# Delta-rule kernel: rows of log decays from memory, spread by a transfer and masked by GpSimd

### What does this kernel compute?

```python
g = -jnp.exp(A_log) * jax.nn.softplus(a + dt_bias)
def step(S, inp):
    qt, kt, vt, gt, bt = inp
    S = S * jnp.exp(gt)[..., None, None]
    v_old = jnp.einsum('bhk,bhkv->bhv', kt, S)
    delta = (vt - v_old) * bt[..., None]
    S = S + jnp.einsum('bhk,bhv->bhkv', kt, delta)
    ot = jnp.einsum('bhk,bhkv->bhv', qt, S)
    return (S, ot)
```

### What was edited?

The rows of G are turned once at the start (transposes instead of products with a three-part split), scaled by -1 from -G, and written to a tensor in memory, with 512 values (four units) for each step and a row of zeros at the end. In each step the sync engine's queue reads the row of the next step into `Gm` on all 128 partitions at once, GpSimd masks it with one affine select, and ScalarE's exponentials read `Gm` instead of the PSUM bank. `sum_decays`, the selection matrix and the bf16 rows are gone. The transposition of the gated output, which uses the same PSUM bank, no longer waits for the exponentials.

```diff
-        Sel = sb("Sel", [P, H + 2, P], BF16)
-        GT = sb("GT", [P, NC, B * P], BF16)
+        Gm = sb("Gm", [P, U, P])
...
+        A_g = nc.dram_tensor("dr_g", (SLOTS + 1, U * P), F32, kind="Internal").ap()
...
+                sp.wait_ge(rows_cleared, 1)
+                sp.dma_start(A_g[SLOTS:SLOTS + 1, :], zeros[0:1].rearrange("p u n -> p (u n)")).then_inc(g_stored, 16)
+                sp.wait_ge(rows_set, 4)
+                rows = A_g[0:SLOTS, :].rearrange("(q c) (b hh n) -> hh q (c b) n", c=NC, b=B, hh=2)
+                for hh in range(2):
+                    sp.dma_start(rows[hh], Grows[hh::2]).then_inc(g_stored, 16)
+                sp.wait_ge(g_stored, 48)
...
-                nc.gpsimd.memset(GT[:], 0.0).then_inc(rows_cleared, 1)
...
-                pe.wait_ge(split_steps, 6)
+                pe.wait_ge(G_neg, 1)
                 for t in range(NC * B):
-                    last = nc.tensor.matmul(bank[4 + t // 4][0:3 * H, (t % 4) * P:(t % 4 + 1) * P],
-                                            G3[:, t, :, :].rearrange("p a h -> p (a h)"), ident[:], start=True, stop=True)
+                    last = nc.tensor.transpose(bank[4 + t // 4][0:H, (t % 4) * P:(t % 4 + 1) * P], nG[:, t, :], ident[:])
...
+                def decays_from_memory(s):
+                    sp.wait_ge(exp_ready.sem, exp_ready.before(s))
+                    settled()
+                    sp.dma_start(Gm[:].rearrange("p u n -> p (u n)"),
+                                 A_g[ds(s + 1, 1), :].rearrange("a n -> (a n)").partition_broadcast(P)).then_inc(decay_in.sem, 16)
...
                         if more or c < NC - 1:
                             blocks_from_memory(s)
+                            decays_from_memory(s + 1)
...
+                def mask_decays(s):
+                    pool.wait_ge(decay_in.sem, decay_in.after(s))
+                    settled()
+                    nc.gpsimd.affine_select(out=Gm[:], in_=Gm[:], compare_op=ALU.is_ge, fill=NEG, base=0,
+                                            pattern=[[0, U], [1, P]], channel_multiplier=-1).then_inc(decay_ready.sem, 1)
...
                             base_case(s, 1, BLK // 2)
+                            mask_decays(s)
                             norms(s)
...
-                        last = nc.scalar.activation(Ex[:, u, :], bank[7][:, u * P:(u + 1) * P], ACT.Exp,
+                        last = nc.scalar.activation(Ex[:, u, :], Gm[:, u, :], ACT.Exp,
                                                     bias=vecF[:, 1, u:u + 1])
...
-                def sum_decays(s, c, hp):
-                    pe.wait_ge(k_copied.sem, k_copied.after(s))
-                    nc.tensor.matmul(bank[7][:], ident16[:], causal16[:], start=True, stop=False, skip_group_check=True)
-                    for hh in range(2):
-                        last = nc.tensor.matmul(bank[7][:].rearrange("p (b h n) -> p b h n", b=B, h=2)[:, :, hh, :],
-                                                Sel[:, ds(2 * hp + hh, 1), :].rearrange("p a n -> p (a n)"),
-                                                GT[:, (c + 1) % NC, :].rearrange("p (b n) -> p b n", b=B),
-                                                start=False, stop=True, skip_group_check=True)
-                    last.then_inc(decay_ready.sem, 1)
...
-                def turn_z(s, exps):
-                    pe.wait_ge(exp_ready.sem, exps)
+                def turn_z(s, copied):
+                    pe.wait_ge(k_copied.sem, copied)
```

More of the change, by code:

```diff
@@ L408, in delta_rule @@
         spread_done = sem("spread_done")
-        split_steps = sem("split_steps")
+        g_stored = sem("g_stored")
         G_turned = sem("G_turned")
-        sel_steps = sem("sel_steps")
         rows_cleared = sem("rows_cleared")
         rows_set = sem("rows_set")
+        A_g = nc.dram_tensor("dr_g", (SLOTS + 1, U * P), F32, kind="Internal").ap()
         with ExitStack() as ctx1, nc.Block() as block:
@@ L429, in delta_rule @@
             beta = sb1("beta", [P, NC * B, H])
[L430 to L433, removed]
+            Grows = sb1("Grows", [H, NC * B, P])
             @block.sync
@@ L494, in _ @@
                 act.wait_ge(G_turned, 1)
-                act.wait_ge(rows_cleared, 1)
                 for n in range(4):
-                    nc.scalar.activation(GT[0:3 * H, 2 * n:2 * n + 2, :].rearrange("p c n -> p (c n)"), bank[4 + n][0:3 * H, :],
-                                         ACT.Copy).then_inc(rows_set, 1)
+                    nc.scalar.activation(Grows[:, 4 * n:4 * n + 4, :].rearrange("p t n -> p (t n)"), bank[4 + n][0:H, :],
+                                         ACT.Copy, scale=-1.0).then_inc(rows_set, 1)
             @block.vector
             def _(dve):
[L502 to L507, removed]
                 dve.wait_ge(ab_ready, 1)
@@ L531, in _ @@
                 nc.vector.tensor_scalar(nG[:], running, -1.0, None, ALU.mult).then_inc(G_neg, 1)
[L533 to L542, removed]
                 dve.wait_ge(G_exp, 2)
@@ L559, in _ @@
                 dve.wait_ge(G_neg, 1)
-                dve.wait_ge(rows_cleared, 2)
+                dve.wait_ge(rows_cleared, 1)
                 spread(vecF_all[:, :SLOTS, 0, :], beta)
@@ L639, in delta_rule @@
         kq_ready = per_slot("kq_ready", 2, -1)
+        decay_in = per_slot("decay_in", 16, -1)
         decay_ready = per_slot("decay_ready", 1, -1)
@@ L801, in _ @@
                     load_out(0, w)
+                decays_from_memory(-1)
                 am_to_memory(-1, -1)
                 blocks_from_memory(-1)
+                decays_from_memory(0)
                 with rounds(sp, HP // 2 - 1) as qq:
@@ L910, in _ @@
                 squares(-1, -1)
+                mask_decays(-1)
                 norms(-1)
@@ L1409, in _ @@
                 sum_squares(-1)
-                sum_decays(-1, -1, 0)
                 turn_v(-1)
@@ L1432, in _ @@
                             multiply_at(s, c, 4)
-                            sum_decays(s, c, q + 1 if c == NC - 1 else q)
                             turn_v(s)
@@ L1440, in _ @@
                             multiply_tx(s, c, 5)
-                            turn_z(s, exp_ready.after(s))
+                            turn_z(s, k_copied.after(s))
                             project(s, c, 4, side(par, c, 2), next_W)
@@ L1457, in _ @@
                             multiply_tx(s, c, l)
-                    turn_z(s, exp_ready.before(SLOTS))
+                    turn_z(s, k_copied.before(SLOTS))
                     output(s, 1)
```

### What does the profiler show before the change?

The page is one execution under the profiler, slowest core; times in us unless marked ns, Lnnn a source line. Parts: engine busy times, 40 slices in busy tenths (PEclk is TensorE's granted clock), DMA queues, the critical chain, the costliest instruction groups (busy, mean ns, idle before and its releaser), DMA issues. The chain is left out here.

```text
span 2805.7 us, 57475 instructions
## 1 busy us (share of the span) xinstructions
PE 2571.3 (92%) x17114; PEld 1894.7 (68%) x17179; DVE 1732.8 (62%) x4207; ACT 1465.2 (52%) x4184; POOL 1035.2 (37%) x3036
## 2 busy tenths in 40 slices
PE   3799999999999999999999969995888886999998
PEld 3688888888888888888888835553333333565554
DVE  3577777777777777777777634543677764454442
ACT  1577777777777777777777611121455551111111
POOL 2366666666666666666666511101000000000000
PEclk8899999999999999999999969997799998999999
DMA  1221121211211212112111130000223313322322
GB/s 39 52 51 47 48 51 40 51 47 39 51 47 48 51 40 51 47 40 51 47 40 40 36 113 1 0 1 12 46 50 53 55 28 101 53 44 29 59 44 40
DMA packets 295944, 124.95 MB, mean 45 GB/s; under 512 B 120944, under 2 KB 290544, under 8 KB 295632
## 3 DMA queue, kind: packets, MB, share of 16 engines
q1 hardware_dynamic: 295632, 121.22, 19.9%
HBM read 80.46 MB, written 23.72 MB: 37 GB/s over the span
## 5 line engine op out<-in xcount | busy, mean ns | idle before, releaser
L1103 DVE SCALAR_TENSOR_TENSOR dr_conv<-PS,dr_cw,dr_conv 128x256 f32<-128x256 f32 x1185 | 570.5, 482 | 243.4 <-ACT dr_conv L947 213.1
L1243 PE MATMUL PS<-Xc,dr_Wp 128*128 128x262 f32 x1584 | 439.8, 400 | 17.0 <-DMA dr_cw<-in_conv_w 12.3
L1243 PEld LDWEIGHTS PS<-Xc,dr_Wp 128*128 128x128 f32 x1584 | 271.9, 191 | 52.3 <-DMA dr_cw<-in_conv_w 12.6
L947 ACT ACTIVATE dr_conv<-PS,dr_cw 128x256 f32<-128x256 f32 x395 | 191.7, 485 | 184.5 <-PE PS L1243 184.5
L853 POOL TENSOR_TENSOR dr_Db<-dr_Db,dr_Dm 32x14 f32<-32x14 f32 (+6 forms) x896 | 231.5, 258 | 71.1 <-POOL dr_Dm L849 0.5
L849 POOL TENSOR_TENSOR dr_Dm<-dr_Db 32x14 f32<-32x14 f32 (+6 forms) x896 | 226.1, 252 | 84.8 <-DMA dr_Db<-dr_am 24.5
L319 POOL TENSOR_TENSOR n_rstd<-n_rstd,half 128x4 f32<-128x4 f32 x16 | 16.9, 1056 | 647.0 <-DVE n_rstd L278 647.0
L2098 ACT ACTIVATE at_PT<-PS 128x512 f32<-128x512 f32 (+3 forms) x384 | 170.0, 489 | 122.5 <-PE PS L2015 100.6
L2117 DVE TENSOR_REDUCE at_mx<-PS 128x1 f32<-128x128 f32 (+7 forms) x256 | 181.0, 751 | 83.6 <-PE PS L1988 81.9
L2365 PE MATMUL PS<-XT,ex_W 128*128 128x512 f32 x512 | 230.8, 593 | 0.0
L2423 ACT ACTIVATE do_sg<-PS 128x512 f32<-128x512 f32 x80 | 47.7, 596 | 317.8 <-PE PS L2365 317.8
(11 more groups left out here) (266 smaller groups left out, 5908.0 us busy)
## 6 DMA issues: line engine op xcount, KB each, us to landing
dr_am<-dr_AM SPq DMA_DIRECT2D x64, 256.0 KB, 2.3
dr_Tm<-dr_t SPq DMA_DIRECT2D x64, 256.0 KB, 2.9
dr_Xm<-dr_x SPq DMA_DIRECT2D x64, 256.0 KB, 3.4
do_cwB<-do_cw_rows SPq DMA_DIRECT2D x64, 256.0 KB, 8.5
dr_Wp<-in_L_W_qkv SPq DMA_DIRECT2D x96, 64.0 KB, 1.9
at_qs<-at_QP SPq DMA_DIRECT2D x96, 64.0 KB
at_ks<-at_QP SPq DMA_DIRECT2D x96, 64.0 KB
ex_W<-in_w SPq DMA_DIRECT2D x16, 256.0 KB, 5.3
```

The source lines that it names most:

```text
L947: nc.scalar.activation(conv[:, kind, hh::2, :], bank[i % 2][:, 0:B * CW].rearrange("p (b n) -> p b n", b=B)[:, :, 0:P], ACT.Copy, scale=cw ...
L1103: ins = nc.vector.scalar_tensor_tensor(out, src[:, :, j:j + P], cw[:, w, hh, kind, j:j + 1], out, ALU.mult, ALU.add)
L1243: last = nc.tensor.matmul(bank[i % 2][:, 0:B * CW].rearrange("p (b n) -> p b n", b=B), Wp[:, w, k, kind, hh, :], Xc[:, (c + 2) % NC, k, :, ...
```

### What were the times without the change?

| | us |
|---|---|
| median time of three runs | 2806.93 |
| profiled execution's own time | 2807.5 |
| span of its trace | 2805.7 |
| stretch of the 64 steps, 97 to 1594 us of the span | 1497.0 |
| TensorE busy in that stretch | 1479.68 |
| VectorE / ScalarE / GpSimd busy in that stretch | 1071.49 / 1112.95 / 910.88 |
| one affine select of GpSimd over 128x512 (L866), mean | 0.63 |
| granted TensorE clock in that stretch, share of full | 1.00 |

### What was predicted before the run?

The prediction took the chain beside TensorE, through VectorE's level 5 copy, to bind: 6 to 16 us gained, against 6 to 12 us for exponentials and about 1 us of setup, gave 2803 us, between 2790 and 2816.

### Did it help?

About level: a run takes 0.38% more time than it did.

The changed kernel takes 2817.29 us (median of six runs, 2813.07 to 2820.38) against 2806.57 us for the kernel before (six runs, 2806.11 to 2808.21). The ratio is 1.0038, with a 95% interval of 1.0026 to 1.005: slower by 10.7 us.

A forecast was written before the change was run, and what follows sets the result against it.

The forecast's parts named there:

- the chain beside TensorE: ScalarE's exponentials, level 4 copies and first tap, then VectorE's taps and level 5 copy, which TensorE's level 5 products need.
- TensorE's 0.43 us a step: What `sum_decays` holds of TensorE in each of 64 steps, 27 us in all; most expected not to reach the end.
- The slack there: At level 5, VectorE's copy was taken to come just in time, with perhaps 0.1 to 0.25 us to spare.
- exponentials from SBUF are slower: On the chain said to bind then: 0.1 to 0.19 us more a step, 6 to 12 us in all.
- the gain is capped by that slack: At level 5 TensorE comes 0.43 us earlier and waits for the copy, so the gain was put at 6 to 16 us.
- the sum: Over the steps: a gain of 6 to 16 us against 6 to 12 us for the exponentials' new source.
- the two terms: Level 5 slack gained, 0.1 to 0.25 us a step, against slower exponentials, 0.1 to 0.19 us a step.
- the mask should cost nothing: On GpSimd just before `norms`: an affine select of 0.63 us was to fit into 0.78 us of idle time.
- The setup: Ahead of the steps: it loses the split and gains a store and its wait, about 1 us net.

### Why was the prediction wrong?

The prediction was 2803 us with a range of 2790 to 2816 us; the kernel took 2817.29 us. Its reading of the chain beside TensorE was right, but it took idle time of GpSimd for free, and it missed two things at other places.

**Right: most of TensorE's 0.43 us a step would not reach the end, since TensorE would wait for VectorE's level 5 copy.** In the kernel after it waits for that copy in 63 steps, 22.6 us in all, a wait that the kernel before did not have. The slack there was forecast at 0.1 to 0.25 us; the copy ended 0.15 us ahead of the products in the kernel before and 0.01 us after.

**Right: exponentials from SBUF are slower.** Four took 1.28 us in place of 1.14, 0.14 us a step; 0.1 to 0.19 had been forecast. They took the slack back almost whole: from the first exponential to the level 5 products it was 4.15 us and is 4.13.

**Wrong without harm: that the gain is capped by that slack.** The undisturbed steps give 5.3 us back in the trace, inside what the sum allowed (from 6 us lost to 10 us gained), but that agreement is luck. By the two terms they would have gained about 0.02 us a step. They gained 0.15, because a wait of 0.20 us at another place went: TensorE's output products had waited for a copy of ScalarE, 10.6 us in all, and wait 1.5 us now. The forecast did not look there.

**Wrong, and the main cause: "the mask should cost nothing", because its 0.63 us fits into the 0.78 us that GpSimd idled just before its power in the norms.** That idle time was not free. It was the reserve from which GpSimd made up for blocks of the inverse that came late from memory. GpSimd works on the blocks, sends them out, and only then can the next ones be loaded, so a delay goes round from step to step until some gap takes it up. Before the change, blocks 1.54 us late were made up within two steps. After it, GpSimd had no gap left in such steps, and ScalarE and VectorE waited for it by up to 1.0 and 2.2 us. That the mask is to blame was shown both ways. The mask alone, put into the kernel before on a tile that nobody reads, made it slower by a ratio of 1.0018 (1.0007 to 1.0029), 4 to 5 us. With the mask made by VectorE in place of GpSimd, the changed kernel took 2808.18 us, 1.0008 (0.9998 to 1.0018) of the kernel before, where the change stands at 1.0038 (1.0026 to 1.005), so most of the loss goes with the mask. The rival, that the added transfer delays everything, fell: the kernel before with the transfer alone took 2807.27 us, a ratio of 1.0004 (0.9994 to 1.0014).

**Missing from the sum: three stands of TensorE where it turns back to the head of its loop.** In the profiled execution they cost 8.8 us against the kernel before, which had none. With the three products put back there was no stand although the transfer was there, and with 51 tiny matmuls once ahead of an unchanged loop there was none either (the turns cost 1.7 us, and the kernel took 2812.62 us, 1.0028 of the kernel before, 1.0018 to 1.0038). So they hang on the place of the loop in TensorE's program; the transfer does not make them, nor the shorter loop by itself. What TensorE waited for is seen in the packets that bring in instructions: in the three stands of the changed kernel it began 1.77 to 1.80 us after the end of one, which had begun 2.9 us ahead; in the kernel before that packet began 4.7 to 5.1 us ahead, and nothing waited. The Trainium skill, "Runtime: NRT & Kernel Launch", section "Instruction fetch mechanics", says that a taken branch to instructions that are not in the engine's window makes the engine fetch them before it goes on. The three stands (1.50, 1.47 and 1.49 us) agree with that; the kernel before has a packet at the same branch and no stand, because it came in time. Why the packet begins later in the changed kernel is not shown beyond that the loop's place decides it.

**The setup, forecast at about 1 us more, did not lengthen.** The first state update of the steps came at 113.91 us of the span, 115.04 before.

**What stays open.** How much of the 10.7 us the stands make in the median. In the traces they are worth about as much as the slower steps, but the kernels with fewer stands were not faster by an amount clear of noise: with the mask on VectorE the ratio was 1.0008 (0.9998 to 1.0018), and with short padding matmuls in TensorE's loop besides, which took two thirds of the loss at the turns away, 1.0014 (1.0004 to 1.0023). Only one execution of each kernel was traced, while the executions of the changed kernel lie 7 us apart and those with the mask on VectorE 11 us, so a share read from one trace need not hold for the median. In the traces the slower steps were more where the stands were gone (+11.88 us against +8.60 with the 51 matmuls ahead). That a stand gives late blocks time to come in would fit, but was only argued. Nor is it shown why some slower steps stay with the mask on VectorE. VectorE waited there for the transfer of the rows, 6.0 us in all; and the quick steps being 0.15 us shorter leaves the loop of blocks through memory less time, which is an argument and no measurement.

### What carries over to other kernels?

Idle time on an engine that takes part in a loop through memory is a reserve against late transfers: before it is filled, look at the slowest steps, and not at the median gap alone (here 0.63 us put into a gap of 0.78 cost 4 to 5 us by itself, with nobody reading the result). Work taken off an engine is worth, at one place, no more than the slack of the chain beside it: 0.43 us taken off gained 0.14 us there, which the slower exponentials took back. And it can gain at another place, here 0.14 us where a wait of 0.20 us went, so list every wait of the engine before. Where a loop of an engine is made shorter or moved, look at its turn in the new trace, and at the packets of instructions there, before the rest is explained.

### What did the hardware show that was not expected?

The stands at the turn are one thing: TensorE's loop head began 1.77 to 1.80 us after the end of a packet of instructions, with the same branch and no stand where that packet began 4.7 to 5.1 us ahead. The other is what followed the first stand. TensorE had stood for 1.50 us, and in the four microseconds behind it the granted clock was 0.59, so mostly the lower of its two levels (1.2 GHz); the sixteen matmuls there took 3.41 us in place of 1.95. Stretches of the kernel after (us, busy of each engine with instructions, granted clock, DMA share, GB/s):

```profile
483.00:487.00 4.00, 4.00 (x20) 3.80 (x20) 2.48 (x7) 2.00 (x5) 1.74 (x5) 0.59 0.43 111
...
859.00:863.00 4.00, 2.60 (x21) 2.31 (x20) 2.49 (x7) 2.28 (x6) 1.65 (x4) 1.00 0.55 149
```

Behind the second turn the clock stayed at 1.00 (2.4 GHz) after a stand of 1.47 us, and TensorE stood a second time for 1.40 us (1.31 us of it behind the end of the next packet of instructions), so that this turn came out as long as the first (26.30 and 26.42 us).
